# Expert rows that carry the residual row and the node number, and a scatter from the expert tiles into the output

## The chip, the cores and the metric

The kernel runs on one core of one Trainium2 chip. Its engines work side by side and meet only at semaphores: TensorE (PE in the profile; its weight loads stand apart as PEld), VectorE (DVE), ScalarE (ACT), GpSimd (POOL) and SyncE (SP). Transfers run on 16 DMA engines; SP and ACT issue plain ones, POOL the indirect ones, which gather or scatter 128 rows by a list of row numbers. The metric is the time of one execution in microseconds on the device, as a median of several runs.

## What is computed

A graph layer over 3125 nodes of 256 numbers and 53125 edges, and behind it a layer in which every node picks one of 32 experts. All values are fp32.

```python
x = x + gnn(layernorm(x), edge_attr, edges, ...)     # messages along the edges, mean per node
xf = layernorm(x)                                    # 3125 x 256
idx = argmax(xf @ router_w.T + router_b)             # one of 32 experts for each row
h   = relu(xf @ W1[idx] + b1[idx])                   # 256 -> 64
out = x + relu(h @ W2[idx] + b2[idx])                # 64 -> 256, and the residual row x
```

## The kernel before

**The edge passes.** The edges lie in 440 tiles of 128. Two passes over the tiles (to and from) take most of the span. In the first, SP loads a tile's table and edge rows, POOL gathers the node rows (line 485) and sends the edge rows into a second order (494), ACT builds a selection matrix (595 to 613), DVE multiplies (905) and adds up (920), PE multiplies (1202, 1203). ACT is in order: between the fourth and the fifth group of eight tiles it copies the turned weights (624) and issues one DMA that fills `xs_dram` with harmless rows (626), and then goes on with the keys of the next tiles (`keyed`). `xs_dram`, the rows by expert, has 56 tiles of 128 rows, 7168 in all; only 3125 of them will belong to a node, and the rest keep the fill.

**The node phase.** 25 blocks of 128 nodes (the last has 53). For each block the sums are turned and multiplied, normalised and routed. The arena's half `S0` holds per block 769 columns: columns 0 to 255 become x1, the row after the graph layer (the residual), 256 to 511 its normalised row, 512 to 767 a helper that the block has used up when x1 is written (1003).

**The expert phase.** DVE works out the slot of every row (1046 to 1078, `slot_xi`). POOL then scatters the 25 blocks of normalised rows into `xs_dram` (533). SP waits for all of them and loads the rows back in 14 groups of four tiles (`load_rows`, 403) into two buffers. Per tile, PE turns the rows (1287), multiplies by the first weights (1298) and by the second (1306); ACT copies and applies the first relu; DVE copies the expert's first weights (1106) and applies the second relu into `y2` (1112). `y2` is one buffer of four tiles: SP stores it to `ys_dram` (412) when its four tiles are done, and DVE may write the next group's first tile only when that store has landed (`ys_out`).

**The way back.** When all 14 stores have landed, POOL gathers the rows of each of the 25 blocks from `ys_dram` by `slot_xi` (543) into eight buffers `yg`, DVE adds the residual row (1130), and SP stores the block to the output (417).

The order on each engine is the order in which the lines are written; nothing reorders them.

Of the kernel before, what the change touches and what calls it, by code (L numbers as in the profile page):

```python
# [5 lines left out]
ALU = mybir.AluOpType  # L6
# [27 lines left out]
ES = 4  # L34
# [3 lines left out]
YG = 8  # L38
NONE = -1048576.0
# [7 lines left out]
def gnn_ffn(nc, x, src, dst, edge, w_fwd, b_fwd, w_back, b_back, gamma, beta,  # L47
# [4 lines left out]
    with ctx:  # L52
# [12 lines left out]
        xs_dram = dram("rows_by_expert", (FT * P, D))  # L65
        ys_dram = dram("outputs_by_expert", (FT * P, D))
# [124 lines left out]
        xt2 = [X[:, i * ES * D:(i + 1) * ES * D].rearrange("p (s w) -> p s w", s=ES) for i in range(2)]  # L191
        xT2, y2 = (X[:, i * ES * D:(i + 1) * ES * D].rearrange("p (s w) -> p s w", s=ES) for i in (2, 3))
# [3 lines left out]
        b1T = rows[0:NH, 360:360 + NX]  # L196

# [54 lines left out]
        xt_in = [sem(f"xt_in{i}") for i in range(2)]  # L252
# [3 lines left out]
        ys_out = sem("ys_out")  # L256
        tiles_known, all_sent = sem("tiles_known"), sem("all_sent")
        y_in = [sem(f"y_in{s}") for s in range(YG)]
        out_ready = sem("out_ready")
# [24 lines left out]
        def _(sp):  # L284
# [76 lines left out]
            sp.wait_ge(loop_done, 1)  # L361
            for r, v in ((bf_r, b_fwd), (bb_r, b_back), (ga_r, gamma), (be_r, beta), (rb_r, router_b)):
                sp.dma_start(r, v.rearrange("(a n) -> a n", a=1).broadcast_to([P, v.shape[0]])).then_inc(rows_in, 16)
# [36 lines left out]
            def load_rows(k):  # L400
                if k >= 2:
                    sp.wait_ge(f_xT, ES * (k - 1))
                sp.dma_start(xt2[k % 2], xs_dram[k * ES * P:(k + 1) * ES * P, :].rearrange("(s p) d -> p s d", p=P)
                             ).then_inc(xt_in[k % 2], 16)

            load_rows(0)
            load_rows(1)
            for k in range(GROUPS_X):
                if k + 2 < GROUPS_X:
                    load_rows(k + 2)  # L410
                sp.wait_ge(f_oc, ES * (k + 1))
                sp.dma_start(ys_dram[k * ES * P:(k + 1) * ES * P, :].rearrange("(s p) d -> p s d", p=P), y2
                             ).then_inc(ys_out, 16)
            for b in range(NBLK):
                n = P if b < NBLK - 1 else TAIL
                sp.wait_ge(out_ready, b + 1)
                sp.dma_start(out[b * P:b * P + n, :], yg[0:n, b % YG, :]).then_inc(out_done[b % YG], 16)
            for s in range(YG):
                sp.wait_ge(out_done[s], 16 * len(range(s, NBLK, YG)))
# [931 lines left out]
```

## Time and profile before

| what | us |
|---|---|
| median of 3 runs (2280.32 to 2282.66) | 2282.55 |
| the profiled execution, its own time | 2279.39 |
| its span in the trace | 2277.5 |
| routing numbers, to the first scatter at 2090.0 | 2071 to 2090 |
| scatter by expert and first load back | 2090 to 2131 |
| expert tiles | 2131 to 2233 |
| gather, residual, store | 2233 to 2277.5 |

The table's last four lines are stretches of the span in microseconds from its start. The profile is one execution taken by the hardware profiler. The chain of waits follows the work that ended last back to what released it; a landing time is that from a DMA's issue to its last semaphore; an `SPq`, `ACTq` or `POOLq` row is one of an engine's issuing queue, and its duration is the time that the issue itself took.

### The profile page before, as it was taken

What the parts mean: (1) busy time and instruction counts of PE and PEld (TensorE: products, weight loads), DVE (VectorE), ACT (ScalarE), POOL (GpSimd) and SP (SyncE); (2) the same over time, 40 slices, a digit from 0 to 9 for tenths busy, and PEclk for the clock granted to TensorE, in tenths of its full rate; (3) what the DMA queues carried; (4) which work ended last, traced back from release to release, by engine and by line L of the source; (5) the groups of instructions that cost most, each with busy time, mean ns of one, the idle gap of its engine ahead of it and who ended that gap; (6) DMA issues with size and microseconds to landing.
All of it is one profiled execution on the core that took longest, in us unless ns stands there. A gap on an engine that the chain in (4) does not pass through costs nothing.

```text
span 2277.5 us, 38849 instructions
## 1 busy us (share of the span) xinstructions
PE 1669.1 (73%) x5336; PEld 983.0 (43%) x5336; DVE 1508.5 (66%) x3241; ACT 1178.4 (52%) x3433; POOL 1374.9 (60%) x1437
## 2 busy tenths in 40 slices
PE   5566666666676666666765999999999978882681
PEld 1233333333333333323332555555555557771571
DVE  6464655665666556555655899999999957775132
ACT  6456566655665666656665455555555534330240
POOL 3376777777777777777777777777777710002204
PEclk6688788888887888889888999999999999996795
DMA  5557555555555555555554666676667721150344
GB/s 184 187 150 253 150 152 153 149 151 150 150 152 149 154 152 151 152 153 153 150 153 118 190 203 196 204 202 200 204 199 204 193 53 33 32 99 26 120 149 134
DMA packets 299054, 347.70 MB, mean 153 GB/s; under 512 B 113321, under 2 KB 252787, under 8 KB 297745
## 3 DMA queue, kind: packets, MB, share of 16 engines
q1 hardware_dynamic: 231224, 158.05, 25.8%
q0 software_dynamic: 66144, 176.68, 25.4%
q10 hardware_dynamic: 1654, 12.64, 1.4%
q8 instruction: 10, 0.16, 0.0%
q14 instruction: 22, 0.18, 0.0%
HBM read 260.17 MB, written 90.28 MB: 154 GB/s over the span
## 4 chain that ended last, share of the span: by engine, by line
PE 29%; issue 24%; POOL 21%; DMA 12%; DVE 9%; DVEq 1%; POOLq 1%; SPq 1%; ACT 0%; ACTq 0%
PE ps L1202 16%; POOL X L485 11%; POOL rows_by_src L494 8%; PE ps L1203 8%; DMA X<-h_rows,X 4%; DMA rows_by_src<-X,slot_to 2%; DMA outputs_by_expert<-X 2%; DMA X<-to_table 2%; PE ps L1227 1%; POOL rows_by_expert L533 1%; POOL X L543 1%; PE ps L1298 1%; DVE X L983 1%; DMA arena<-in_dst_dram 1%; DVE arena L934 1%
## 5 line engine op out<-in xcount | busy, mean ns | idle before, releaser
L1202 PE MATMUL ps<-X,PROH 128*128 128x512 f32 x1760 | 1024.5, 666 | 423.4 <-DVE PROH L905 422.5
L485 POOL DMA_INDIRECT X<-h_rows,X x880 | 844.5, 960 | 344.7 <-issue 222.6
L920 DVE TENSOR_TENSOR arena<-arena,ps 128x769 f32 x880 | 835.5, 949 | 30.0 <-PE ps L1203 28.2
L598 ACT ACTIVATE PROH<-dist,ones_m 128x128 f32<-128x128 f32 x880 | 353.4, 402 | 602.1 <-PE ps L1203 570.3
L905 DVE TENSOR_TENSOR PROH<-X 128x256 f32<-128x256 f32 x880 | 376.6, 428 | 412.8 <-DMA X<-h_rows,X 303.9
L1202 PEld LDWEIGHTS ps<-X,PROH 128*128 128x128 f32 x1760 | 346.9, 209 | 560.6 <-DVE PROH L905 513.8
L1203 PEld LDWEIGHTS ps<-PROH 128*128 128x128 f32 x1760 | 362.4, 206 | 483.1 <-issue 483.1
L1203 PE MATMUL ps<-PROH 128*128 128x257 f32 x1760 | 563.8, 404 | 0.0
L494 POOL DMA_INDIRECT rows_by_src<-X,slot_to x440 | 444.1, 1009 | 149.1 <-issue 126.8
L595 ACT ACTIVATE dist<-iota_f,key_blk 128x128 f32<-128x128 f32 x440 | 176.7, 401 | 14.3
L595 ACT ACTIVATE dist<-iota_f,X 128x128 f32<-128x128 f32 x440 | 170.7, 388 | 11.6 <-DMA X<-rows_by_src 11.6
L613 ACT ACTIVATE key_blk<-key_dst,first_n 128x1 f32<-128x1 f32 x440 | 129.6, 295 | 53.9
L1227 PE MATMUL ps<-w_gnn,X 128*128 128x256 f32 x600 | 140.4, 384 | 0.0
L607 ACT ACTIVATE late<-X,first_e 128x1 f32<-128x1 int32 x440 | 123.8, 281 | 29.3 <-DMA X<-to_table 22.1
L527 POOL TENSOR_TENSOR arena<-arena,X 128x256 f32 x25 | 17.7, 708 | 198.9 <-DMA arena<-in_x_dram 198.9
L610 ACT ACTIVATE key_dst<-late,X 128x1 f32<-128x1 f32 x440 | 129.6, 295 | 14.4
L1227 PEld LDWEIGHTS ps<-w_gnn,X 128*128 128x128 f32 x600 | 110.5, 191 | 13.6 <-DVE X L979 0.5
L543 POOL DMA_INDIRECT X<-outputs_by_expert,rows x25 | 25.2, 1010 | 120.0 <-DMA outputs_by_expert<-X 112.7
L1112 DVE TENSOR_SCALAR X<-ps 128x256 f32<-128x256 f32 x56 | 23.7, 423 | 102.2 <-PE ps L1306 61.4
L678 ACT ACTIVATE X<-ps 128x256 f32<-128x256 f32 x56 | 21.5, 383 | 86.5 <-PE ps L1287 86.5
L893 DVE SCALAR_TENSOR_TENSOR outside<-key_blk 128x2 f32<-128x2 f32 x220 | 34.3, 156 | 37.1 <-ACT key_blk L613 29.4
L533 POOL DMA_INDIRECT rows_by_expert<-arena,rows x25 | 25.8, 1034 | 49.9 <-DVEq L1079 42.6
(212 smaller groups left out, 979.4 us busy)
## 6 DMA issues: line engine op xcount, KB each, us to landing
X<-rows_by_src SPq DMA_DIRECT2D x440, 129.0 KB
X<-in_edge_attr_dram SPq DMA_DIRECT2D x440, 128.0 KB, 2.3
X<-h_rows,X POOLq DMA_INDIRECT x880, 2.9
rows_by_expert<-w_gnn ACTq DMA_DIRECT2D x1, 7168.0 KB, 24.1
X<-rows_by_expert SPq DMA_DIRECT2D x14, 512.0 KB, 3.9
outputs_by_expert<-X SPq DMA_DIRECT2D x14, 512.0 KB, 3.1
X<-to_table SPq DMA_DIRECT2D x440, 3.0 KB
rows_by_src<-X,slot_to POOLq DMA_INDIRECT x440
```

The source lines that it names most:

```text
L485: g.indirect_dma_start(out=Xv[:, u, at_:at_ + D], out_offset=None, in_=table_rows[:, :], in_offset=bass.IndirectOffsetOnAxis(ap=Xi[:, u, 2 ...
L494: g.indirect_dma_start(out=from_dram[:, :], out_offset=bass.IndirectOffsetOnAxis(ap=slot_to[:, u:u + 1], axis=0), in_=Xv[:, u, D:D + SENT] ...
L595: a.activation(dist[:, (u % 2) * P:(u % 2 + 1) * P], iota_f[:, :], ACT.Square, bias=key).then_inc(dist_ready, 1)
L598: a.activation(OHv[:, u % RING, :], dist[:, (u % 2) * P:(u % 2 + 1) * P], ACT.Relu, scale=-1.0, bias=ones_m[:, 0:1]).then_inc(oh_ready, 1)
L607: a.activation(late[:, w:w + 1], Xi[:, u, 2 * D + EDGE:2 * D + EDGE + 1], ACT.Relu, scale=-1.0, bias=first_e[:, bass.ds(n, 1)]).then_inc(l ...
L610: a.activation(key_dst[:, w:w + 1], late[:, w:w + 1], ACT.Identity, scale=4096.0, bias=Xv[:, u, 2 * D + NDST:2 * D + NDST + 1]).then_inc(k ...
L613: a.activation(key_blk[:, u:u + 1], key_dst[:, w:w + 1], ACT.Identity, bias=first_n[:, bass.ds(n, 1)]).then_inc(key_done, 1)
L905: v.tensor_tensor(PRv[:, u % RING, 0:D], Xv[:, u, 0:D], Xv[:, u, D:2 * D], ALU.mult).then_inc(prod_ready, 1)
L920: v.tensor_tensor(sums, sums, ps[u % RING][:, 0:SW], ALU.add).then_inc(summed, 1)
L1202: nc.tensor.matmul(acc[:, 0:512], OHv[:, u % RING, :], Xv[:, u, 0:2 * D], start=True, stop=True)
L1203: nc.tensor.matmul(acc[:, 512:SW], OHv[:, u % RING, :], PRv[:, u % RING, :], start=True, stop=True).then_inc(mm_done, 1)
L1227: last = nc.tensor.matmul(ps[2][:, 0:D], ST[:, d, kk, :], w_gnn[:, (d * 6 + kk) * D:(d * 6 + kk + 1) * D], start=(d == 0 and kk == 0), sto ...
```

## The change

A row by expert becomes 513 words wide: the residual row, the normalised row and, as an integer, the node's number. POOL writes the numbers into column 512 of each block by one iota, once x1 is there for all blocks, and scatters columns 0 to 512. The fill takes its rows from `pad_row`, which POOL prepares in the prologue: zeros and the node number 1048576, which lies out of bounds of the output. It is issued at the same place of ACT's queue, as rows of 513 words in place of runs of 2048. The expert rows are loaded into four buffers in the arena (where the blocks have been scattered away); a buffer is loaded again when the four tiles of its earlier group have landed in the output. DVE adds the residual in the step that applies the relu, and writes into one of the eight buffers `yg`, once the scatter eight tiles earlier has landed. POOL scatters each finished tile into the output by the node numbers of its rows, and leaves out the rows with a number out of bounds. `ys_dram`, its stores, the gathers of the way back, the separate addition and the stores of blocks are gone. SP waits once for the fill before it loads the biases into the columns of `rows` that the fill reads; PE's six matmuls without a use ahead of the expert tiles read `w_gnn` in place of the arena.

The order of POOL's rows from the first scatter to the end, before (`rows` holds `slot_xi`, `X` holds `yg`):

```order
L533 DMA rows_by_expert<-arena,rows 7168x256 [waits slots_x_ready,xs_init]
L533 DMA rows_by_expert<-arena,rows 7168x256 x24
L543 DMA X<-outputs_by_expert,rows 128x256 [waits ys_out]
L543 DMA X<-outputs_by_expert,rows 128x256 x7
L543 DMA X<-outputs_by_expert,rows 128x256 [waits out_done0]
```

and now:

```order
L526 IOTA arena 128x25 [waits x1_done]
L532 DMA rows_by_expert<-arena,rows 7168x513 [waits slots_x_ready,xs_init,ids_ready]
L532 DMA rows_by_expert<-arena,rows 7168x513 x24
L539 DMA out_dram<-X,arena 3125x256 [waits f_oc] x56
```

The gathers that waited for the last store have gone, and 56 scatters stand in their place, each behind its own tile's result.

SP's rows in the expert phase, before:

```order
L403 DMA X<-rows_by_expert 128x4x256 [waits xs_out]
L403 DMA X<-rows_by_expert 128x4x256
L403 DMA X<-rows_by_expert 128x4x256 [waits f_xT]
L412 DMA outputs_by_expert<-X 128x4x256 [waits f_oc]
```

and now:

```order
L407 DMA arena<-rows_by_expert 128x4x513 [waits xs_out]
L407 DMA arena<-rows_by_expert 128x4x513 x3
L407 DMA arena<-rows_by_expert 128x4x513 [waits out_done2,out_done3,out_done1,out_done0]
L407 DMA arena<-rows_by_expert 128x4x513 [waits out_done6,out_done7,out_done5,out_done4]
```

SP only loads now; four groups go out at once, and a later one stands behind the scatters of the group whose buffer it takes.

ACT's rows between the fourth and the fifth group of the first edge pass, before:

```order
L624 ACTIVATE w_gnn<-ps 128x512 [waits wt_ready,from_init,tables_done]
L624 ACTIVATE w_gnn<-ps 128x512 [waits wt_ready] x5
L626 DMA rows_by_expert<-w_gnn 896x1x2048 [waits wt_read]
L607 ACTIVATE late<-X,first_e 128x1
```

and now:

```order
L621 ACTIVATE w_gnn<-ps 128x512 [waits wt_ready,from_init,tables_done]
L621 ACTIVATE w_gnn<-ps 128x512 [waits wt_ready] x5
L623 DMA rows_by_expert<-rows 7168x1x513 [waits pad_ready]
L604 ACTIVATE late<-X,first_e 128x1
```

The fill stands where it stood, ahead of the next tile's keys, as 7168 pieces of 513 words where it was 896 of 2048.

The diff, cut to its core:

```diff
+XR = 2 * D + 1
+XB = 4
...
-        xs_dram = dram("rows_by_expert", (FT * P, D))
-        ys_dram = dram("outputs_by_expert", (FT * P, D))
+        xs_dram = dram("rows_by_expert", (FT * P, XR))
...
+            g.memset(pad_row[:, 0:XR - 1], 0.0).then_inc(pad_ready, 1)
+            g.memset(pad_row[:, XR - 1:XR].bitcast(I32), 1 << 20).then_inc(pad_ready, 1)
...
+            g.wait_ge(x1_done, NBLK)
+            g.iota(node_id, pattern=[[P, NBLK]], base=0, channel_multiplier=1).then_inc(ids_ready, 1)
...
-                    in_=S0[0:n, b, D:2 * D], in_offset=None).then_inc(xs_out, 16)
+                    in_=S0[0:n, b, 0:XR], in_offset=None).then_inc(xs_out, 16)
...
-            g.wait_ge(ys_out, 16 * GROUPS_X)
-            for b in range(NBLK):
...
+            for t in range(FT):
+                g.wait_ge(f_oc, t + 1)
                 g.indirect_dma_start(
-                    out=yg[0:n, b % YG, :], out_offset=None, in_=ys_dram[:, :],
-                    in_offset=bass.IndirectOffsetOnAxis(ap=slot_xi[0:n, b:b + 1], axis=0)).then_inc(y_in[b % YG], 16)
+                    out=out[:, :], out_offset=bass.IndirectOffsetOnAxis(
+                        ap=xt2[t // ES % XB][:, t % ES, XR - 1:XR].bitcast(I32), axis=0),
+                    in_=yg[:, t % YG, :], in_offset=None, bounds_check=N - 1, oob_is_err=False).then_inc(out_done[t % YG], 16)
...
-            a.wait_ge(wt_read, 6)
-            a.dma_start(xs_dram.rearrange("(p g a) w -> p g (a w)", p=P, a=8),
-                        w_gnn[:, 0:8 * D].rearrange("p (g w) -> p g w", g=1).broadcast_to([P, FT // 8, 8 * D])
+            a.wait_ge(pad_ready, 2)
+            a.dma_start(xs_dram.rearrange("(p g) w -> p g w", p=P),
+                        pad_row.rearrange("p (g w) -> p g w", g=1).broadcast_to([P, FT, XR])
                         ).then_inc(xs_init, 16)
...
             def load_rows(k):
-                if k >= 2:
-                    sp.wait_ge(f_xT, ES * (k - 1))
+                if k >= XB:
+                    for t in range((k - XB) * ES, (k - XB + 1) * ES):
+                        sp.wait_ge(out_done[t % YG], 16 * (t // YG + 1))
...
             def results(t):
-                if t % ES == 0 and t:
-                    v.wait_ge(ys_out, 16 * (t // ES))
+                if t >= YG:
+                    v.wait_ge(out_done[t % YG], 16 * (t // YG))
                 v.wait_ge(f_o, t + 1)
-                v.tensor_scalar(y2[:, t % ES, :], f_o_ps[t % 3], 0.0, None, ALU.max).then_inc(f_oc, 1)
+                v.scalar_tensor_tensor(yg[:, t % YG, :], f_o_ps[t % 3], 0.0, xt2[t // ES % XB][:, t % ES, 0:D],
+                                       ALU.max, ALU.add).then_inc(f_oc, 1)
```

## Rows read from the trace of the kernel before

**Rows 1.** Busy time by stretch: stretch, length, engines' busy time, clock, DMA share, GB/s.

```profile
60.00:2060.00 2000.00, 1537.77 (x4654) 883.14 (x4654) 1399.90 (x2893) 1096.86 (x3232) 1306.32 (x1345) 0.90 0.54 156
2090.00:2128.00 38.00, 5.46 (x12) 3.83 (x12) 5.69 (x13) 0.00 (x0) 25.84 (x25) 0.54 0.24 85
2128.00:2235.00 107.00, 84.04 (x560) 76.98 (x560) 32.42 (x109) 41.66 (x112) 0.00 (x0) 0.91 0.43 138
2235.00:2278.00 43.00, 0.00 (x0) 0.00 (x0) 10.62 (x25) 0.00 (x0) 25.25 (x25) 0.50 0.52 150
```

**Rows 2.** The chain that ended last, from 2120 on: start, length, what.

```profile
2121.61 5.59 DMA rows_by_expert<-arena,rows
2127.21 3.88 DMA X<-rows_by_expert
2131.13 2.08 PE ps L1287 x8
2141.35 3.12 DMA outputs_by_expert<-X
2148.11 3.19 DMA outputs_by_expert<-X
...
2232.69 2.89 DMA outputs_by_expert<-X
...
2266.83 5.80 DMA X<-outputs_by_expert,rows
```

**Rows 3.** Waits from 2060 to the end: total us, times, longest.

```profile
POOL X L543 <- DMA outputs_by_expert<-X: 112.7, 1, 112.7
...
POOL rows_by_expert L533 <- DVEq L1079: 42.6, 1, 42.6
DVE X L1112 <- DMA outputs_by_expert<-X: 40.8, 13, 4.7
```

**Rows 4.** Timeline of the expert tiles, DVE and PE: start, us, engine, line.

```profile
2136.71 0.42 DVE L1112 TENSOR_SCALAR X<-ps 128x256 f32<-128x256 f32 x1 [39.00 <-PE ps L1306]
...
2137.16 0.61 PE L1298 MATMUL ps<-X,PROH 128*128 128x128 f32 x4
...
2138.24 0.42 DVE L1112 TENSOR_SCALAR X<-ps 128x256 f32<-128x256 f32 x1 [0.94 <-PE ps L1306]
...
2142.47 0.61 PE L1298 MATMUL ps<-X,PROH 128*128 128x128 f32 x4
...
2232.24 0.42 DVE L1112 TENSOR_SCALAR X<-ps 128x256 f32<-128x256 f32 x1 [0.58 <-PE ps L1306]
```

**Rows 5.** A sum of DVE as wide as the new one (line 979): durations in ns.

```profile
L979 DVE SCALAR_TENSOR_TENSOR X<-X,arena,ps x25: 472/481/482, 1855.8 to 2054.4; 128x256 f32<-128x256 f32 x25
```

**Rows 6.** Timeline of POOL: its first gather, the first edge pass, the scatter by expert.

```profile
91.26 1.13 POOL L485 DMA_INDIRECT X<-h_rows,X  x1 [42.94 <-DMA X<-to_table]
...
121.04 0.96 POOL L485 DMA_INDIRECT X<-h_rows,X  x1 [0.30 <-issue]
122.30 1.02 POOL L494 DMA_INDIRECT rows_by_src<-X,slot_to  x1 [0.30 <-issue]
...
2092.44 0.98 POOL L533 DMA_INDIRECT rows_by_expert<-arena,rows  x1 [0.30 <-issue]
2093.72 0.96 POOL L533 DMA_INDIRECT rows_by_expert<-arena,rows  x1 [0.30 <-issue]
```

**Rows 7.** The stores of blocks (line 417): duration of the issue in ns, landing.

```profile
L417 SPq DMA_DIRECT2D out_dram<-X x25: 258/332/357, 2239.1 to 2273.1; - x25
...
DMA to landing us min/median/max: 2.0/2.6/4.0
```

**Rows 8.** The scatters by expert (line 533): durations in ns, landing.

```profile
L533 POOL DMA_INDIRECT rows_by_expert<-arena,rows x25: 956/960/2123, 2090.0 to 2121.6; - x25
...
DMA to landing us min/median/max: 2.4/2.4/5.6
```

**Rows 9.** Timeline of ACT and POOL around the fill.

```profile
181.53 0.60 ACTq L626 DMA_DIRECT2D rows_by_expert<-w_gnn  x1
182.43 0.29 ACT L607 ACTIVATE late<-X,first_e 128x1 f32<-128x1 int32 x1 [0.93 <-ACT w_gnn L624]
...
186.99 1.02 POOL L494 DMA_INDIRECT rows_by_src<-X,slot_to  x1 [8.01 <-DVE slot_to L899]
```

**Rows 10.** DMA issues of the page: KB each, median us to landing.

```profile
rows_by_expert<-w_gnn ACTq DMA_DIRECT2D x1, 7168.0 KB, 24.1
```

**Rows 11.** Stretches as in rows 1: a 5160-byte fill, this fill, the first load back.

```profile
15.00:20.00 5.00, 1.56 (x9) 0.61 (x7) 1.01 (x5) 4.81 (x14) 0.00 (x0) 1.00 1.02 412
...
182.00:206.00 24.00, 13.69 (x32) 6.72 (x32) 12.21 (x28) 14.41 (x45) 13.02 (x13) 0.86 0.98 379
2127.00:2131.00 4.00, 0.00 (x0) 0.00 (x0) 0.00 (x0) 0.00 (x0) 0.00 (x0) 0.50 0.62 208
```

**Rows 12.** Issues on SP's queue while it loads the expert weights (2048 pieces each).

```profile
L375 SPq DMA_DIRECT2D arena<-in_L_ffn_W_dram x4: 412/1111/6198, 1998.8 to 2004.8; - x4
...
DMA to landing us min/median/max: 4.5/8.0/11.5
...
1999.27 1.64 SPq L375 DMA_DIRECT2D arena<-in_L_ffn_W_dram  x1
...
2004.82 6.20 SPq L375 DMA_DIRECT2D arena<-in_L_ffn_W_dram  x1
```

**Rows 13.** What POOL waited for from 160 to 300: total us, times, longest.

```profile
POOL rows_by_src L494 <- DVE slot_to L899: 11.5, 4, 8.0
POOL X L485 <- DMA X<-to_table: 2.0, 2, 1.7
```

More of the change, by code:

```diff
@@ L189, in gnn_ffn @@
         R3 = w_gnn[0:1, 0:FT * (NX - 1)]
-        xt2 = [X[:, i * ES * D:(i + 1) * ES * D].rearrange("p (s w) -> p s w", s=ES) for i in range(2)]
-        xT2, y2 = (X[:, i * ES * D:(i + 1) * ES * D].rearrange("p (s w) -> p s w", s=ES) for i in (2, 3))
+        xt2 = [arena[:, i * ES * XR:(i + 1) * ES * XR].rearrange("p (s w) -> p s w", s=ES) for i in range(XB)]
+        assert XB * ES * XR <= FROM_AT
+        xT2 = X[:, YG * D:(YG + ES) * D].rearrange("p (s w) -> p s w", s=ES)
         w1s = PROH[:, 0:ES * 3 * NH].rearrange("p (s w) -> p s w", s=ES)
@@ L196, in gnn_ffn @@
         b1T = rows[0:NH, 360:360 + NX]
+        pad_row = rows[:, 0:XR]
+        node_id = S0[:, :, 2 * D].bitcast(I32)
         ps = [ctx.enter_context(nc.psum_tensor(f"ps{i}", [P, 1024], F32)) for i in range(4)]
@@ L251, in gnn_ffn @@
         slots_x_ready, xs_out = sem("slots_x_ready"), sem("xs_out")
-        xt_in = [sem(f"xt_in{i}") for i in range(2)]
+        xt_in = [sem(f"xt_in{i}") for i in range(XB)]
+        pad_ready, ids_ready = sem("pad_ready"), sem("ids_ready")
         f_xT, f_xTc, f_w1, f_h, f_hTc, f_o, f_oc = (
             sem(n) for n in ("f_xT", "f_xTc", "f_w1", "f_h", "f_hTc", "f_o", "f_oc"))
-        ys_out = sem("ys_out")
         tiles_known, all_sent = sem("tiles_known"), sem("all_sent")
-        y_in = [sem(f"y_in{s}") for s in range(YG)]
-        out_ready = sem("out_ready")
         out_done = [sem(f"out_done{s}") for s in range(YG)]
@@ L400, in load_rows @@
             def load_rows(k):
-                if k >= 2:
-                    sp.wait_ge(f_xT, ES * (k - 1))
[L403 to L407, printed above, removed]
-            for k in range(GROUPS_X):
[L409 to L413, printed above, removed]
-            for b in range(NBLK):
-                n = P if b < NBLK - 1 else TAIL
-                sp.wait_ge(out_ready, b + 1)
-                sp.dma_start(out[b * P:b * P + n, :], yg[0:n, b % YG, :]).then_inc(out_done[b % YG], 16)
+                if k >= XB:
+                    for t in range((k - XB) * ES, (k - XB + 1) * ES):
+                        sp.wait_ge(out_done[t % YG], 16 * (t // YG + 1))
+                sp.dma_start(xt2[k % XB], xs_dram[k * ES * P:(k + 1) * ES * P, :].rearrange("(s p) d -> p s d", p=P)
+                             ).then_inc(xt_in[k % XB], 16)
+            for k in range(GROUPS_X):
+                load_rows(k)
             for s in range(YG):
-                sp.wait_ge(out_done[s], 16 * len(range(s, NBLK, YG)))
+                sp.wait_ge(out_done[s], 16 * len(range(s, FT, YG)))
         @block.gpsimd
@@ L1124, in _ @@
                     results(t - 2)
-            for b in range(NBLK):
-                n = P if b < NBLK - 1 else TAIL
-                v.wait_ge(y_in[b % YG], 16 * (b // YG + 1))
-                y = yg[0:n, b % YG, :]
-                v.tensor_tensor(y, y, S0[0:n, b, 0:D], ALU.add).then_inc(out_ready, 1)
         @block.tensor
@@ L1282, in rows_T @@
                     k = t // ES
[L1283 removed]
+                    pe.wait_ge(xt_in[k % XB], 16 * (k // XB + 1))
                 if t >= 3:
@@ L1311, in _ @@
             for i in range(6):
-                nc.tensor.matmul(f_o_ps[i % 3], ident[:, :], arena[:, 0:D], start=True, stop=True)
+                nc.tensor.matmul(f_o_ps[i % 3], ident[:, :], w_gnn[:, 0:D], start=True, stop=True)
             rows_T(0)
```

9 lines of the change are left out of this document (3 added, 6 removed).

## The prediction

> **What bounds the kernel now.** I read the stretches first [rows 1], then the chain [rows 2], then the waits [rows 3] and the timelines. In the edge passes no engine is full over the whole stretch, but in the first one POOL is the bound: its gathers and sends follow each other with nothing between them but a gap of 0.30 us (0.96 + 0.30 and 1.02 + 0.30 us) [rows 6], so whatever makes POOL idle there is lost for good. After 2090 the work is a chain of three pieces, and the reader should see that no engine is full in any of them [rows 1]:
>
> - a: scatter by expert and first load, 2090.0 to 2131.1, 41.1 us. 25 scatters at about 1.27 us, then 5.6 us for the last one and 3.9 us for the load [rows 2, 6].
> - b: expert tiles, 2131.1 to 2232.7 (the last result's end), 101.5 us [rows 2, 4]. The chain steps from store to store, 6.8 us apart; DVE waits for them 13 times, 40.8 us in all [rows 2, 3], as its result buffer holds one group only.
> - c: the way back, 2232.7 to the end at 2277.5, 44.8 us. POOL waits for the last store and only then starts 25 gathers [rows 2, 3].
>
> **Piece a, changed.** The scatters number 25 as before, and their pace is that of POOL's issue: 128 rows take 0.98 or 0.96 us [rows 6], and the DMA engines are 24% busy meanwhile [rows 1], so twice the bytes fit. The last block has 53 rows and lands after 5.6 us where the median is 2.4 [rows 8]; if those 3.2 us are data, they double, if they are the end of a queue, nothing comes. I take +2. The first load moves 1026 KB for 512. It lands in 3.88 us [rows 2]; the quickest store lands in 2.0 [rows 7], so 1.9 us are taken as data and come again: +1.9 (between 0 and 3.9, were all of it data). The iota waits for x1, which POOL has long before its numbers: it is idle 42.6 us there [rows 3]. Two memsets in the prologue end long before POOL's first gather, behind 42.9 us of idle time [rows 6]; without that cover the three would cost a few us. Sum of a: +3.9.
>
> **Piece b, changed.** The wait for the stores is gone. What is late next? PE: between stores a tile takes 5.31 / 4 = 1.33 us (2137.16 to 2142.47) [rows 4]. POOL must issue one scatter per tile; the send with a bounds check takes 1.02 + 0.30 = 1.32 us in the loop [rows 6], a hair below. DVE has 0.48 us for the wider step, taken from a sum as wide [rows 5], in place of 0.42 [rows 4], and a quarter of a us for the weights' copy; it does not bind. DVE's new wait is for the scatter eight tiles back: 8 x 1.33 = 10.6 us, against 2.4 to landing [rows 8]; covered. Queued behind that wait are the next tile's weights, for which PE waits. SP's new wait, for the four scatters of the group four back, leaves some 6 us: the last of them has landed about 2.6 us after its result and the load takes 5.8, 8.4 together; that result lies 13 tiles ahead of the new group's first, which PE turns two tiles early, so 11 x 1.33 = 14.6 us are there. So I let PE set the pace: first result 5.6 us after the load [rows 2, 4], the second 1.5 later, 54 more at 1.33 (71.8), 0.5 for the last: 79.4 us for 101.5, a gain of 22.1. With tiles at POOL's pace plus some waiting, 1.40, it would be 18.
>
> **Piece c, changed.** The gathers, additions and stores fall away; after the last result stands one scatter: 2.4 us to landing [rows 8], 0.2 for the start and 0.4 for the end, as from the last store's landing (2273.1 + 4.0) to 2277.5 [rows 7]. 3.0 for 44.8: a gain of 41.8 (with the scatter's longest landing, 5.6, it is 38.6).
>
> **The fill.** Here the change costs something, and it is far from the place that it is made for. Before, 896 pieces of 8 KB, 56 on each of 16 DMA engines, took 24.1 us to land [rows 10]; ACT's issue took 0.60 us and the keys went on at once [rows 9]. Now there are 7168 pieces of 2052 bytes, 448 on each engine, 14.7 MB. Nearly full, the engines move 412 GB/s in 5160-byte rows and 379 with this fill; the 1 KB load moves 208 at a share of 0.62, so 335 [rows 11]. Per engine that is 21 to 25.7 bytes per ns, 80 to 98 ns for a piece; I take 92.
>
> How many pieces can ACT hand over before its issue stands still? No ACT row shows it. The nearest rows are SP's loads of expert weights: 128 pieces per engine are issued in 0.41 us, the next 128, right behind, take 1.64, and a later one 6.20, as long as the data ahead of it [rows 12]. So more than 128 fit, and 256 do not. If ACT's issue obeys the same limit, it lasts until all but some 150 to 256 of 448 pieces have been moved: 192 x 92 = 18 us to 298 x 92 = 27 us; I take 24. ACT is in order: behind the fill stand the next tiles' keys, for the keys waits DVE, for DVE's slots waits POOL's send (the 8.0 us before 186.99 is that wait, for the weights turned) [rows 9, 13]. POOL is the bound, so 24 us are lost. Against that, the old fill made POOL wait some 4 us after it (13.5 us in the two rows, less the 8.0 and the usual 0.3 of the other five) [rows 13]: they go, and I put 1 in their place for the last 150 pieces, which still run beside the loop. Net +21, with +13 to +30 as bounds if the issue stands still.
>
> **The sum.** 2279.4 (the profiled execution) + 3.9 - 22.1 - 41.8 + 21 = 2240.4. The median of the runs lies 3.2 above that execution; I add half of it: 2242.
>
> **Rivals.**
> 1. ACT's issue does not stand still, since a lone DMA may be taken in whole. For it: 0.60 us for the old fill [rows 9], and every long issue on SP had others ahead of it [rows 12]. Against it: the same rows, where the issue lasts as long as data ahead drain. Then the fill only crowds the loop's loads, for twice the bytes: 4 us lost before become 2 to 9, net +1. 2279.4 - 60.0 + 1, and 1.6 as above: 2222. The Trainium skill, "DMA: Bandwidth & Descriptors", section "Issuing engines are not separate DMA queues", says that the time on the sequencer to start a DMA is usually small relative to the DMA itself. By that rule this rival holds; of this trace the 0.60 of 24.1 us agrees, and the 6.20 of an issue whose kind lands in 11.5 at most does not.
> 2. The expert tiles do not reach PE's pace: loads of 1 MB and scatters crowd each other, and DVE or PE waits for landings. At 1.6 us a tile 55 x 0.27 = 15 us of b's gain go: 2257. For it: POOL has only 0.01 us to spare per tile; against: the bytes, 1.03 MB loaded and, as 3125 of 7168 rows are real, 0.23 MB written per 5.3 us, are 237 GB/s, below the 335 to 412 [rows 11].
> 3. Slower: pieces of 2052 bytes, none of which begins where the last one's line ends, cost far more than 92 ns while ACT stands still. From (60 + 3) / 298 = 212 ns on it eats all gains; at 250 ns the issue lasts 75 us, and the time is 2242 + 51 = 2293. Against it: 5160-byte rows, as odd, moved at 412 GB/s [rows 11].
> 4. The scatters into the output do not run beside the tiles, so that c's gain is given back: with half of the 56 left behind the last tile, 28 x 1.32 = 37 us, 2279. Against it: POOL has no other work there [rows 1].
>
> **How the numbers follow.** Forecast 50%, rival 1 28%, rival 2 12%, rival 3 4%, rival 4 2%, and 4% for things between them, on the fast side. The range reaches from rival 1 with 6 us less (2216) to the forecast with the block at its upper bound, 30, and the scatter's long landing and a tile pace of 1.40 (2242 + 9 + 3 + 4, and some of rival 2: 2262). About 0.2% is what can be told from no change: faster by more 0.94, within 0.02 (rival 4), slower 0.04 (rival 3).
>
> **What would show it.** ACT's fill row (0.60 us now): some 20 us or more and POOL idle as long before its next send, for the forecast; under 1 us for rival 1. Expert tiles 1.33 us apart on PE with no wait for landings; the span's end about 3 us after the last result; the scatter by expert still 1.27 us apart. I am wrong if the issue is short, if tiles are 1.5 us apart or more, or if the edge passes lose more than 30 us.

## The result: slower by 0.4%, where 1.8% faster was forecast

| | us |
|---|---|
| kernel before, median of 7 runs (2279.09 to 2282.66) | 2282.15 |
| changed kernel, median of 7 runs (2287.88 to 2293.84) | 2291.75 |
| ratio, 95% interval | 1.0042 [1.003, 1.0054] |
| predicted | 2242 (2216 to 2262) |
| profiled execution of the changed kernel: own time, span | 2293.72, 2290.8 |

Set beside the pieces of the prediction (before: its own rows; after: the rows below):

| piece | before | predicted | after | miss |
|---|---|---|---|---|
| start to the first scatter by expert | 2090.0 | +21 | 2139.5 (+49.5) | +28.5 |
| a: scatter by expert, first load | 41.1 | 45.0 | 59.2 | +14.2 |
| b: expert tiles | 101.5 | 79.4 | 81.2 | +1.8 |
| c: last result to the end | 44.8 | 3.0 | 10.8 | +7.8 |

The misses add up to 52.3 us, which is 2290.8 less the 2238.5 that the prediction's terms give for the span. The expert tiles and the way back gained 54.3 us, of the 63.9 forecast; the two stretches in which rows of 2052 bytes are written lost 67.6.

**The fill and the scatter by expert**, busy time by stretch of the changed kernel (columns as in [rows 1]):

```profile
182.00:206.00 24.00, 11.35 (x22) 5.96 (x23) 9.55 (x24) 12.91 (x41) 9.97 (x10) 0.69 1.01 194
206.00:230.00 24.00, 9.72 (x19) 4.77 (x18) 6.37 (x15) 8.43 (x25) 8.94 (x9) 0.67 1.11 224
230.00:260.00 30.00, 13.89 (x25) 6.12 (x26) 9.81 (x23) 9.94 (x30) 11.87 (x12) 0.76 1.06 226
260.00:290.00 30.00, 16.61 (x29) 7.34 (x29) 10.55 (x24) 10.84 (x34) 14.26 (x14) 0.73 1.07 208
2139.00:2172.00 33.00, 4.43 (x12) 3.35 (x12) 6.22 (x13) 0.00 (x0) 25.15 (x25) 0.55 0.93 116
2172.00:2199.00 27.00, 0.24 (x1) 0.24 (x2) 0.00 (x0) 0.00 (x0) 0.88 (x1) 0.50 0.74 144
2199.00:2280.00 81.00, 78.91 (x560) 73.25 (x560) 34.71 (x109) 41.65 (x112) 53.13 (x54) 0.96 0.64 207
2282.00:2291.00 9.00, 0.00 (x0) 0.00 (x0) 0.00 (x0) 0.00 (x0) 0.57 (x1) 0.57 0.00 0
```

The DMA engines are full for over 100 us after the fill is issued and move 194 to 226 GB/s meanwhile; the old fill kept them full for 24 us at 379 [rows 11]. Full engines that move half as much are engines whose packets take longer. The same shows from 2139 on: a share of 0.93 at 116 GB/s, for 0.24 at 85 before [rows 1]. In the tiles PE is busy 78.9 of 81 us. In the last 9 us nothing moves, and only the end of POOL's last scatter still runs.

Timeline of ACT and POOL at the fill, and the waits from 160 to 300 (total us, times, longest), of the changed kernel:

```profile
181.55 0.60 ACTq L623 DMA_DIRECT2D rows_by_expert<-rows  x1
182.45 0.29 ACT L604 ACTIVATE late<-X,first_e 128x1 f32<-128x1 int32 x1 [0.26 <-issue]
...
187.02 1.01 POOL L490 DMA_INDIRECT rows_by_src<-X,slot_to  x1 [7.11 <-DVE slot_to L896]
```

```profile
ACT late L604 <- DMA X<-to_table: 58.4, 17, 13.6
...
POOL X L481 <- DMA X<-to_table: 41.6, 16, 4.6
...
POOL rows_by_src L490 <- DVE slot_to L896: 14.0, 2, 7.1
```

ACT's issue took 0.60 us, as before [rows 9], and the keys went on at once. What POOL lost, it lost behind the small loads of the table of slots: 41.6 us for 2.0 before [rows 13]. These loads stood in line behind the fill's packets: the two of this stretch whose landing the trace tells took 20.9 and 14.8 us, the others up to 400 us took 1.7 to 3.0.

The scatters, and the chain that ended last (start, length, what):

```profile
L532 POOL DMA_INDIRECT rows_by_expert<-arena,rows x25: 965/969/2097, 2139.5 to 2171.3; - x25
DMA to landing us min/median/max: 6.5/18.4/21.7
```

```profile
2171.32 21.66 DMA rows_by_expert<-arena,rows
2193.00 5.72 DMA arena<-rows_by_expert
2198.76 2.08 PE ps L1279 x8
...
2225.91 6.11 DMA out_dram<-X,arena
2232.10 7.17 DMA arena<-rows_by_expert
...
2248.90 6.73 DMA out_dram<-X,arena
2255.71 5.75 DMA arena<-rows_by_expert
...
2280.30 0.98 POOL out_dram L539
2281.28 1.29 POOLq L54
```

The scatters by expert still start 1.27 us apart, but land after 18.4 us (median) for 2.4 [rows 8]. In the tiles the chain twice runs through a scatter into the output and the load that waited for it. After the last scatter the chain goes into POOL's own queue, at line 54, where the program's block ends. The scatters into the output themselves land quickly:

```profile
L539 POOL DMA_INDIRECT out_dram<-X,arena x56: 982/982/1017, 2205.8 to 2281.6; - x56
...
DMA to landing us min/median/max: 2.1/3.7/6.1
```

Between, PE's multiplication by the first weights (line 1290) shows the pace of the tiles, four tiles in 5.30 us, 1.33 each:

```profile
2210.28 0.61 PE L1290 MATMUL ps<-X,PROH 128*128 128x128 f32 x4
...
2215.58 0.61 PE L1290 MATMUL ps<-X,PROH 128*128 128x128 f32 x4
```

The trace records each DMA packet, and the times of a piece below are worked out from those of the fill. The 7168 pieces of 2052 bytes took 160 ns in the mean and 85 in the median: most were as quick as the prediction wanted (92), and 16% took over 200 ns, some over 1000. They spread over 104.6 us from the first to the last. The scatter's 1562 packets of two rows (4104 bytes) took 275 ns in the median and 467 in the mean, where those of 4096 bytes took 182 in the median before.

### The profile page after: what moved, and what is told of

The parts are those of the page before. It is cut to its first block, busy times and chain, and to the rows that moved or that the text cites. A ratio compares the mean times of both kernels' runs of the same rounds, so it can differ in the third digit from the quotient of the medians.

```text
span 2290.8 us, 38931 instructions
## 1 busy us (share of the span) xinstructions
PE 1675.5 (73%) x5336; PEld 981.4 (43%) x5336; DVE 1498.4 (65%) x3216; ACT 1181.0 (52%) x3433; POOL 1411.8 (62%) x1471
## 4 chain that ended last, share of the span: by engine, by line
PE 29%; issue 23%; POOL 20%; DMA 15%; DVE 9%; POOLq 1%; DVEq 1%; SPq 1%; ACT 1%; ACTq 0%
PE ps L1194 16%; POOL X L481 11%; PE ps L1195 8%; POOL rows_by_src L490 8%; DMA X<-h_rows,X 4%; DMA X<-to_table 3%; DMA rows_by_src<-X,slot_to 3%; PE ps L1219 1%; POOL rows_by_expert L532 1%; DMA X<-rows_by_src 1%; DMA rows_by_expert<-arena,rows 1%; DMA arena<-rows_by_expert 1%; DVE X L980 1%; DMA arena<-in_dst_dram 1%; DVE arena L931 1%
## 5 line engine op out<-in xcount | busy, mean ns | idle before, releaser
L539 POOL DMA_INDIRECT out_dram<-X,arena x56 | 55.1, 984 | 54.6 <-DVE X L1109 36.4
L1109 DVE SCALAR_TENSOR_TENSOR X<-ps,arena 128x256 f32<-128x256 f32 x56 | 23.8, 425 | 92.3 <-PE ps L1298 91.9
L1279 PE MATMUL ps<-ident,arena 128*128 128x128 f32 x224 | 36.3, 287 | 38.5 <-DMA arena<-rows_by_expert 38.4
```

## The experiments

Kernels of one paragraph ran on one chip unless it says otherwise. Landing is that of the fill, from its issue. The diffs are cut to the lines that matter; the fill's constant row changes with them.

**1. Other row widths.** Theory A: it is the odd multiple of 4 bytes, in start or length. B: any piece a little over 2048 is slow. C: it is the bytes and their number alone.

```diff
-XR = 2 * D + 1
+XR = 514      # second run: 528
...
-                        ap=xt2[t // ES % XB][:, t % ES, XR - 1:XR].bitcast(I32), axis=0),
+                        ap=xt2[t // ES % XB][:, t % ES, 2 * D:2 * D + 1].bitcast(I32), axis=0),
```

The third run has rows 514 words apart, of which the fill writes and the load reads 513.

> The rows by expert are 514 words (2056 bytes) wide, one word that is carried for nothing; fill, scatter and load are as in the changed kernel otherwise. Three theories on why writes of 2052-byte rows went at 120 to 240 GB/s. A: rows that begin and end at odd multiples of 4 bytes are slow to write. Then the last scatter by expert lands in 5 to 8 us (21.7 with 513 words), the first scatter starts by 2105 (2139.5), and the time is about 2240. B: pieces a little over 2048 bytes are slow, whatever their start: nothing moves, about 2292. C: the bytes and the number of pieces alone make it: nothing moves, about 2292.

> The rows by expert are 528 words wide (2112 bytes, a multiple of 64). Theory A: as with 514 words, about 2240. If whole lines of 64 bytes were what a write needs, this one is fast and the one with 514 words is not, or less so. Theories B and C: about 2295, with 3% more bytes.

> As with 514 words, but the fill writes 513 words of each row (and the load reads as many), so its pieces are 2052 bytes long and all begin at a multiple of 8 bytes. If the start decides (A, starts), the fill is as quick as with 514 words and the first scatter starts by 2105. If the length decides (A, lengths, or B), the first scatter starts at 2130 to 2140 as in the changed kernel, while the last scatter still lands in 5 to 8 us.

| row, distance (bytes) | time, ratio | fill: mean ns of a piece, landing us | first scatter | scatters' landing, median and longest |
|---|---|---|---|---|
| 2056, 2056 | 2255.79, 0.9876 [0.986, 0.9893] | 121, 79.9 | 2118.4 | 3.1, 8.4 |
| 2112, 2112 | 2243.34, 0.9818 [0.9801, 0.9834] | 89.5, 57.2 | 2108.9 | 2.8, 8.5 |
| 2052, 2056 | 2259.41 (one run) | 125, 83.2 | 2121.8 | 3.0, 8.4 |

B and C fall: more bytes are quicker. Length falls too, as 2052 bytes at a distance of 2056 do what 2056 do. Where rows lie on multiples of 8 bytes, the scatter does not stall at all; the fill is mended by half, and with 2112 altogether. In the stretches of the kernel with 2112 the full engines move again what they moved for the old fill:

```profile
182.00:206.00 24.00, 13.97 (x32) 6.67 (x32) 12.73 (x31) 15.88 (x50) 14.04 (x14) 0.86 1.03 382
206.00:230.00 24.00, 12.38 (x28) 5.83 (x28) 10.54 (x23) 12.69 (x38) 14.23 (x15) 0.86 1.06 391
```

**2. Pieces of two rows, and the changed kernel again.** The layout as changed, the fill in 3584 pieces of 4104 bytes, which all begin on multiples of 8 (on the chip of paragraph 1):

```diff
-            a.dma_start(xs_dram.rearrange("(p g) w -> p g w", p=P),
-                        pad_row.rearrange("p (g w) -> p g w", g=1).broadcast_to([P, FT, XR])
+            a.dma_start(xs_dram.rearrange("(p g a) w -> p g (a w)", p=P, a=2),
+                        rows[:, 0:2 * XR].rearrange("p (g w) -> p g w", g=1).broadcast_to([P, FT // 2, 2 * XR])
```

> As the changed kernel with 513 words, but the fill comes from two such rows side by side: 3584 pieces of 4104 bytes that begin and end at multiples of 8 bytes, the same bytes in all. Theory A: the fill no longer holds up the edge pass, first scatter by 2105, but the last scatter still lands in about 21.7 us; about 2255. Theory C (bytes): first scatter at 2139 as before, about 2292. Theory B: as A here.

Measured: 2308.4 us, 1.0102 [1.0086, 1.0119]. A piece took 309 ns, 154 per row where it was 160, and the expectation failed: a start on a multiple of 8 is not enough by itself. Even the scatter, not touched, landed slower than in the first profile (24.3 in the median, 31.4 the longest). So the changed kernel was run three times more, on three chips:

> The changed kernel again, unaltered, on the chip and in the rounds of the three beside it. If its fill and its slow scatters are the kernel's and not one execution's, the fill's pieces take 150 to 170 ns, the first scatter by expert stands near 2139.5 us, the last scatter by expert lands about 21 us after its issue, and the time is 2288 to 2294 us. If the stalls differ from chip to chip, the first scatter moves by over 10 us, and the run of two-row pieces of 4104 bytes has to be read against this one.

> The changed kernel once more, unaltered, on the chip of the seven writes. If the spread between its two earlier executions (the first scatter by expert at 2139.5 and at 2151.2 us) is one of chips, its fill pieces have here the mean time of write 1 of the seven, and its last scatter by expert lands 20 to 35 us after its issue; time 2288 to 2320 us.

> The changed kernel, unaltered, on the chip of the other three and in the same rounds: the reference for the far fill. 2288 to 2320 us by its earlier executions.

They gave 2316.71, 2319.56 and 2316.7 us, with fill pieces of 175 to 182 ns and last landings of 29 to 32 us, while the kernel before kept its 2284 to 2285. The stalls of 2052-byte rows, and they alone, differ by some 25 us between the first result and these three; the first profile is the mild one. Whether that is the chip or where the rows lie in memory, no run tells, so times of different chips are compared only where it is said. The run of two-row pieces, on yet another chip, stands 8 to 11 us below these three, and its fill landed after 92.0 us for their 121 to 124; part of that may be the chip.

**3. The fill alone on multiples of 64** (on the chip of the first repeat). The layout keeps rows of 2052 bytes; the fill writes the same region from a constant in 4032 pieces of 3648 bytes. Beside it, rows of 2112 bytes with the fill in pieces of two rows.

```diff
+            a.dma_start(xs_dram.rearrange("(p q) w -> p (q w)", p=112).rearrange("p (g w) -> p g w", w=912),
+                        pad_row[0:112].rearrange("p (g w) -> p g w", g=1).broadcast_to([112, FT * P * XR // 112 // 912, 912])
```

> The changed kernel's rows of 513 words (2052 bytes) unchanged; the fill alone is sent from a constant tile in 4032 pieces of 3648 bytes, each of which begins on a multiple of 64 bytes. Theory start: these pieces take 3648/4096 x 181 = 161 ns, the fill 41 us, the first scatter by expert stands near 2105 us in place of 2139.5; the 25 scatters still write rows of 2052 bytes, so the last one's landing stays near 21 us and the first load comes 59 us after the first scatter; the time is near 2293.7 - 36 = 2258. Theory layout (something in the whole region's size, not the pieces' starts): the fill's pieces again take over 250 ns and the first scatter stands near 2140, the time near 2292.

> Rows of 528 words (2112 bytes) as in the run with such rows, and the fill sent from a constant tile in pieces of two rows (4224 bytes), so half as many pieces of the same bytes. The constant puts a number beyond the last node in the id word; the padding rows' other words become finite numbers near nothing, and no row that is kept reads them. Theory start (a written piece that begins on a multiple of 64 bytes has no stall): pieces of 4224 bytes at about 4224/4096 x 181 = 187 ns, 3584 x 187 / 16 = 42 us of fill in place of 57, the first scatter by expert near 2100 us in place of 2109, the time near 2236. Theory length (the run of two-row pieces was slow because a piece over 4096 bytes is): pieces again over 300 ns, 3584 x 309 / 16 = 69 us, the first scatter near 2121, the time near 2256.

The aligned fill landed after 59.4 us for 121.1 in the repeat, the first scatter came at 2123.7 for 2151.2, and the time was 2283.54 for 2316.71: 33 us less by the cutting of the fill alone, 36 expected, though it landed 18 us later than the 41 us expected. The scatter's landing stayed (24.0 and 30.9 us for 24.1 and 31.9). So fill and scatter are two costs of one layout. With two rows of 2112 a piece took 169 ns, so a length over 4096 bytes is not what makes 4104 slow; but the time, 2245.85, is no better than with one row (2243.34, on another chip), so the expected gain from fewer pieces (a time near 2236) did not show.

**4. Kinds of writes side by side.** Behind the fill of the kernel with rows of 528 words, ACT issues seven more writes of 3584 pieces each into a scratch region. Runs 1 and 2 share a chip, runs 3 and 4 a second one, and run 5 has a third. The diff is that of runs 1 and 2; the others add the order in which the pieces are handed out.

```diff
+            for i, (w, pitch, at) in enumerate(PROBES):
+                a.dma_start(scratch[i:i + 1, at:at + P * 28 * pitch].rearrange(
+                                "a (p g w) -> (a p) g w", p=P, w=pitch)[:, :, 0:w],
+                            rows[:, 0:w].rearrange("p (g w) -> p g w", g=1).broadcast_to([P, 28, w])
+                            ).then_inc(probed, 16)
```

> The kernel with rows of 528 words and its fill in pieces of 4224 bytes, and right behind that fill seven more writes into a scratch region that nothing reads, 3584 pieces each, one after the other in ScalarE's DMA queue during the first edge pass: (1) 2052 bytes one behind the other, as the changed kernel's fill; (2) 2052 bytes every 2112, each beginning 4 bytes after a multiple of 64; (3) 2052 bytes every 2112, each beginning on a multiple of 64; (4) 2112 bytes one behind the other; (5) 2056 one behind the other; (6) 4104 one behind the other; (7) 4224 one behind the other. Mean times of a piece. Theory start (a piece that begins off a multiple of 64 bytes stalls): 1 and 2 alike at 150 to 180 ns, 5 at 120, 6 near 300, and 3 and 4 at 90, 7 at 170. Theory neighbour (what stalls is that two pieces share 64 bytes, which two engines then write at once): 1, 5 and 6 slow, but 2 as quick as 3, 90 ns. Theory end (a piece that ends off a multiple of 64 is slow by itself): 3 as slow as 2. The time of the whole means nothing here.

> The same seven writes in the reverse order, so that each stands beside other tiles of the edge pass. If the order matters nothing, each kind's mean time of a piece is within 15% of that of the run before; if the writes at the head of the queue suffer for their place, the means change over to the other end.

> As the run of seven writes, with seven other kinds, 3584 pieces each: (1) 2052 bytes one behind the other, each of the 128 partitions writing 28 neighbours in a row, as the changed kernel's fill; (2) 2052 bytes, the same region, but each partition writing every 128th piece, so that neighbours belong to different partitions; (3) 2056 one behind the other, (4) 2064, (5) 2080, handed out as in 1; (6) 2048 bytes every 2052, so that a gap of 4 bytes lies between neighbours, which still share 64 bytes; (7) 4104 handed out as in 2. Theory moment (what costs is that neighbours that share 64 bytes are written at the same time): 1 and 6 over 150 ns, 2 near 110 to 130 (odd start alone), 7 near 2 x 110 = 220 where it was 505 to 912, 3, 4 and 5 all over 110. Theory word (what costs is a shared group of 8, 16 or 32 bytes): 2 as slow as 1, and of 3, 4 and 5 those from the group's size on at 92 ns.

> The same seven kinds in the reverse order. Whichever theory holds, the kinds that are quick (under 100 ns) keep their mean within 5%, as those on multiples of 64 did in both orders; the kinds that stall may change by a factor of two with their place, and only their standing above the quick ones counts.

> Seven more kinds of writes behind the fill, 3584 pieces each. In the far order (each partition writes every 128th piece): (1) 2112 bytes one behind the other, (2) 2052 every 2112, beginning 4 bytes after a multiple of 64, (3) 2080 one behind the other, (5) 2048 every 2052, (7) 2052 one behind the other. In the near order (28 neighbours for each partition): (4) 2052 every 2080 on multiples of 32, (6) 2048 one behind the other. Theory shared group (what costs is a group of 32 bytes into which two pieces write, whenever they do): 1, 3, 4 and 6 at 90 to 100 ns, 2 at 110 to 130, 5 and 7 over 200. Theory order (the far order costs by itself): 1, 2 and 3 over 200 too.

Mean ns of a piece, by bytes and distance (near: a partition writes 28 neighbours; far: every 128th piece):

| kind | runs 1 and 2 | runs 3 and 4 | run 5 |
|---|---|---|---|
| 2052 every 2052, near | 416, 163 | 416, 153 | |
| 2052 every 2052, far | | 333, 208 | 165 |
| 2048 every 2052, near (far in run 5) | | 218, 309 | 239 |
| 4104 every 4104, near (far in runs 3, 4) | 505, 912 | 333, 393 | |
| 2056 every 2056, near | 124, 177 | 142, 130 | |
| 2064 every 2064, near | | 108, 106 | |
| 2080 every 2080, near (far in run 5) | | 92, 116 | 92 |
| 2112 every 2112, near (far in run 5) | 92, 92 | | 92 |
| 2052 every 2112, on 64s, near | 96, 93 | | |
| 2052 every 2080, on 32s, near | | | 112 |
| 2048 every 2048, near | | | 108 |
| 2052 every 2112, 4 bytes later, near (far in run 5) | 130, 109 | | 92 |

The table divides the queue by the order in which pieces start. The 16 engines drift apart, so at its two ends a stretch holds some of its neighbour's time. In the middle half of their stretches (1792 pieces) the quick kinds agree in all runs: 92 ns for 2080 bytes, as expected, 92 for 2112, 93 for 2052 on 64s, 87 for 2048. The 116 and 108 of the table came from slow neighbours.

The last line decides on the large cost. Every piece there begins and ends off its 32 bytes, but no two pieces write into the same 32. In the middle half it costs 109 and 112 ns in the near order and 92 in the far one, where the same 2052 bytes one behind the other cost 153 to 416 and 165 to 333. In these runs the large cost came only where two pieces write into one group of 32 bytes; with rows on multiples of 32 it ends.

Two things do not fit a rule that sharing alone sets the price. First, a smaller cost comes without it: in the near order pieces four bytes off, and those of 2052 every 2080 (112 in all, 116 in the middle half, where 90 to 100 was expected), lie 17 to 24 ns above 92 though no two share a group, and 2064, which do share, cost no more (110 and 112). Second, sharing is not enough. Pieces of 2056, 4104 and 5160 bytes, one behind the other, all leave a remainder of 8 by 32. The first cost 121 to 177 ns; 4104 cost 309 to 912. The 640 pieces of 5160 bytes in the kernel before (the fill of [rows 11]) took 202 ns in the mean and 227 at most: no stall at all.

The far order, meant to part neighbours in time, mended nothing. That it does part them is what the edit means to do; no row tells when each neighbour was written. The stretches of run 5, by the landings of its writes (221 to 237 is 2112 far, 241 to 257 is 2052 four bytes later, 261 to 276 is 2080 far, 280 to 300 is 2052 every 2080, 304 to 350 is 2048 every 2052):

```profile
221.00:237.00 16.00, 0.00 (x0) 0.00 (x0) 0.00 (x0) 0.00 (x0) 0.00 (x0) 0.50 1.06 388
241.00:257.00 16.00, 0.00 (x0) 0.00 (x0) 0.00 (x0) 0.00 (x0) 0.00 (x0) 0.50 1.06 377
261.00:276.00 15.00, 0.00 (x0) 0.00 (x0) 0.00 (x0) 0.00 (x0) 0.00 (x0) 0.50 1.06 382
280.00:300.00 20.00, 0.00 (x0) 0.00 (x0) 0.00 (x0) 0.00 (x0) 0.00 (x0) 0.50 1.06 307
304.00:350.00 46.00, 0.00 (x0) 0.00 (x0) 0.00 (x0) 0.00 (x0) 0.00 (x0) 0.50 1.04 123
```

The slow kinds moved by a factor of over two with their place in the queue, where 15% was expected; only the quick ones keep their time.

No engine computes in these stretches, since ACT is held with its issues. The rows of its queue in run 1:

```profile
181.63 0.59 ACTq L625 DMA_DIRECT2D rows_by_expert<-rows  x1
182.26 289.08 ACTq L629 DMA_DIRECT2D scratch<-rows  x7
```

A first DMA of 3584 pieces is taken in 0.59 us; the one right behind it held ACT for 24.2 us (also in run 5), and the seven together for 289.

The far order in the changed kernel itself:

```diff
-            a.dma_start(xs_dram.rearrange("(p g) w -> p g w", p=P),
+            a.dma_start(xs_dram.rearrange("(g p) w -> p g w", p=P),
```

> The changed kernel with one edit: partition p fills rows p, p + 128, p + 256 and so on in place of 56 neighbours. Same bytes, same odd starts, same 7168 pieces. Theory moment: the fill's pieces take 110 to 130 ns in place of 160 to 176, the fill lands some 30 us earlier, the first scatter by expert moves from 2140 to 2158 back to about 2115 to 2125, and the time falls to 2270 to 2285; the scatter by expert keeps its stalls. Theory word: nothing changes, 2290 to 2320.

Measured: 2391.86 us for 2316.7 of the changed kernel on the same chip; the fill landed after 200.9 us for 123.7. It is slower by 75 us where the theory of the same moment wanted some 30 less: if the far order parts the neighbours as it is meant to, that theory falls here too.

**5. Versions that beat both.** Rows of 528 words, and the fill issued when the edge loop is done, ahead of the node phase, so that SP no longer waits for it; then the same with 520 words, on another chip.

```diff
-XR = 2 * D + 1
+XR = 528
...
             a.wait_ge(loop_done, 1)
+            a.wait_ge(pad_ready, 2)
+            a.dma_start(xs_dram.rearrange("(p g) w -> p (g w)", p=P).rearrange("p (g w) -> p g w", w=704),
+                        pad_row.rearrange("p (g w) -> p g w", g=1).broadcast_to([P, FT * XR // 704, 704])
+                        ).then_inc(xs_init, 16)
```

> Rows of 528 words (2112 bytes), and the fill no longer ahead of the edge pass but issued by ScalarE when the edge loop is done, ahead of the node phase, from a constant tile in pieces of 2816 bytes; the wait for it ahead of the edge pass's loads is gone. Theory cover (what the fill cost was its crowding of the edge pass's first gathers; the node phase has slack for 15 MB): GpSimd's waits on the table of slots between 160 and 400 us fall to the 2 to 12 us of before, the first scatter by expert stands near 2090 to 2095 us, and with the 137 us from there to the end as in the run with rows of 528 words the time is near 2229 (2226 to 2234). Rival: the node phase's own transfers are crowded as much as the edge pass's were: then the first scatter by expert moves to about 2105 and the time is near 2242.

> The kernel with rows of 528 words and the fill ahead of the node phase, with rows of 520 words (2080 bytes, multiples of 32 and not of 64) and fill pieces of 2240 bytes. Theory shared group: nothing changes, 2230 to 2237 us, the scatter by expert lands within 9 us of its last issue. If 64 bytes are the group, the scatter stalls and the time is 2245 or more.

Measured: 2233.68 us, 0.978 [0.976, 0.98], and 2235.33 us, 0.9787 [0.9771, 0.9804]; both as expected. With 528 words POOL waited 0.3 us for the table loads, and the first scatter came at 2095.6, just where the kernel before with a late gather (experiment 6) has it. The chain of that run:

```profile
2127.43 8.48 DMA rows_by_expert<-arena,rows
2135.93 5.53 DMA arena<-rows_by_expert
2141.50 2.08 PE ps L1278 x8
...
2220.10 0.44 DVE X L1108
...
2220.83 0.98 POOL out_dram L538
2221.81 1.29 POOLq L54
```

Piece a takes 45.9 us (2095.6 to 2141.5), b 79.0 (to 2220.5): the prediction's 45.0 and 79.4. Piece c takes 10.8 again, to the span's end at 2231.3.

**6. The tail.** The kernel before, with one more gather on POOL when all stores have landed:

```diff
+            for s in range(YG):
+                g.wait_ge(out_done[s], 16 * len(range(s, NBLK, YG)))
+            g.indirect_dma_start(
+                out=yg[0:P, 0, :], out_offset=None, in_=ys_dram[:, :],
+                in_offset=bass.IndirectOffsetOnAxis(ap=slot_xi[0:P, 0:1], axis=0)).then_inc(y_in[0], 16)
+            g.wait_ge(y_in[0], 16 * 5)
```

> The kernel before, with one more gather of 128 rows on GpSimd when all stores of the output have landed (nobody uses what it fetches). Theory drain (the program ends some 8 us after GpSimd's last indirect DMA, whatever that is): the gather starts near 2277.3 and takes 1 us, the end comes 8 us later, so the span is near 2286.5 and the time 9 us more than before, 2291 to 2294 (ratio 1.004). Theory scatter (only scatters into the output with rows left out have that tail): the gather lands after 2 to 3 us and the span ends near 2281, the time 4 us more than before.

```profile
core 0 of [0], span 2290.3 us
...
2281.65 0.96 POOL L548 DMA_INDIRECT X<-outputs_by_expert,rows  x1 [9.37 <-DMA out_dram<-X]
```

Measured: 2292.08 us for 2284.79, 1.0034 [1.0023, 1.0046]. The gather ends at 2282.61 and the program 7.7 us later. (The stores landed some 4 us later than in the profile of before; the rest is the tail.) A plain gather does it as well as a scatter into the output. The trace has a row for the tail: POOL's DRAIN in its issuing queue, where the program's block ends. In the changed kernel, in this run and in the kernel before (its length in ns, then its start):

```profile
L54 POOLq DRAIN  x1: 10011/10011/10011, 2280.6 to 2280.6; - x1
...
L52 POOLq DRAIN  x1: 5542/5542/5542, 2284.5 to 2284.5; - x1
...
L52 POOLq DRAIN  x1: 12757/12757/12757, 2262.6 to 2262.6; - x1
```

It ends 8.0, 7.5 and 7.0 us after POOL's last indirect DMA. In the kernel before it lies beside the last stores: its last gather ends at 2268.4, the DRAIN at 2275.4 and the program at 2277.5. Whether late work of another kind on POOL would have the same tail, no run tells.

## Why the prediction was wrong, step by step

- **What bounds the kernel: held.** POOL's idle time in the first edge pass was lost for good, and the end is a chain of three pieces.
- **The fill: this step failed**, twice over. First the mechanism: "If ACT's issue obeys the same limit" it does not; the issue took 0.60 us, as rival 1 had it. The Trainium skill, "DMA: Bandwidth & Descriptors", section "Issuing engines are not separate DMA queues", says that the time on the sequencer is usually small relative to the DMA; the 0.60 us agrees, an issue behind the fill in experiment 4 (24.2 us, of 57.0 to its landing in run 5) does not. The two kinds of rows agree after all: an issue stands still behind DMAs that are still queued, and a lone one does not. Then the price: "80 to 98 ns for a piece; I take 92". It was 160 in the mean, and the first scatter came 49.5 us later for +21. The bounds "+13 to +30" do not follow from the prediction's own 18 to 27 us of issue, which give 15 to 24. Rival 1's +1 for mere crowding was further off. Rows of 2112 bytes at the same place cost 89.5 ns a piece, the price of the prediction, and no issue stood still, but the first scatter still came 13 to 19 us late by crowding alone (2108.9, for 2095.6 in experiment 6 and 2090.0 in the profile of before).
- **Rival 3 had the cause and was given 4%.** It named the pieces none of which begins where a line ends, with ACT's issue as the lever, which wasn't there. What argued it down was "5160-byte rows, as odd, moved at 412 GB/s". They are not as odd: 5160 is a multiple of 8 and 2052 is not. Nor does one quick row clear its remainder: 4104 leaves the same 8 by 32 as 5160 and is slow (experiment 4). That rival 3's 2293 us lie beside the measured 2291.75 is luck: they stand for 250 ns a piece and an issue of 75 us, and 160 ns and 0.60 us were measured.
- **Piece a, the scatter's landing: mis-sized.** The pace of 1.27 us and the load (5.72 for 5.8) held. The last landing was taken at +2 and measured +16.1 (21.66 for 5.59), since rows of the same 2052 bytes are written here. With 2112 bytes it was 8.48, +2.9, so those 3.2 us over the median were data for the most part.
- **Piece b: held to 1.8 us.** PE sets the pace at 1.33 us. The small miss is two waits for loads: a scatter into the output landed in 6.1 and 6.7 us instead of 2.6, and the load behind it in 7.2 and 5.8.
- **Piece c: mis-sized by 7.8 us.** "after the last result stands one scatter: 2.4 us to landing, 0.2 for the start and 0.4 for the end": the end was taken from a store of SP's. With POOL's indirect DMA last it takes some 8 us (experiment 6), in a DRAIN that stood in the trace of before, hidden.
- Rivals 2 and 4 did not come about: the tiles were 1.33 us apart, and the 56 scatters ran beside them.

Of the forecast's own signs of being wrong two came true: a short issue, and an edge pass that loses more than 30 us.

What stays open: what in the memory makes a shared group of 32 bytes dear, and why 5160-byte pieces share without a stall; what the smaller cost of near pieces off their 32 bytes is; why the scatter does not stall at multiples of 8 while the fill still does a little; why the stalls differ between the first result and the repeats.

## What to carry to other kernels

Give rows that DMAs write one behind the other a length that is a multiple of 32 bytes: 513 words cost this kernel some 48 to 73 us against 528 (on different chips), and 520 were as good as 528 with the fill behind the edge loop (2235.33 and 2233.68 us, on two chips). All such kinds that ran here were quick away from slow neighbours; of those with a remainder of 8 one was quick, one was slower by a third or more, and one by a factor of about two to five (4104 against 4224 bytes). So measure a written row of the same length before calling it harmless, since neither its size nor its remainder gave its price. A bulk write belongs where its bytes meet slack: behind the edge loop it cost 0 to 5.6 us, in it 13 to 19 (against the first scatter at 2095.6 and at 2090.0). And a program that ends with an indirect DMA on POOL must count the some 8 us behind it.

## What the runs showed of the hardware that was not expected

- Writes whose neighbours share a group of 32 bytes can be dear: 2052 bytes every 2052 took 153 to 416 ns a piece, every 2112 four bytes off 92 to 130. In the changed kernel's fill the median stays at 85; 1.1% of the pieces took over 1000 ns. Pieces of 5160 bytes share too and did not stall.
- The cost differs from one chip's runs to the next (2291.75 to 2319.56 us for one kernel) where the kernel before agrees within 0.2%.
- A lone DMA of 7168 pieces is issued in 0.60 us; one of 3584 right behind another holds the queue for 24.2, seven for 289.
- POOL's DRAIN ends 7.0 to 8.0 us after its last indirect DMA, and the program ended 7.7 to 8.3 us after it where nothing hid that, though scatters into the output land after 3.7 in the median.
